# Two metaformer layers on one core: other orders between the fourth normalisation and the second gates, and four steps in other PSUM banks

**Trace summary.** The page is one execution under the profiler, slowest core; times in us unless marked ns, Lnnn a source line. Parts: engine busy times, 40 slices in busy tenths (PEclk is TensorE's granted clock), DMA queues, the critical chain, the costliest instruction groups (busy, mean ns, idle before and its releaser), DMA issues.

```text
span 300.5 us, 6447 instructions
## 1 busy us (share of the span) xinstructions
PE 274.8 (91%) x2472; PEld 141.0 (47%) x2472; DVE 157.0 (52%) x359; ACT 142.1 (47%) x225; POOL 33.4 (11%) x74
## 2 busy tenths in 40 slices
PE   5899999998888977999898999997989999999994
PEld 4464353365654445566344633352324444444672
DVE  3686968686542464275723254737343153344544
ACT  3632325236256662017632256435355666655672
POOL 5125555200045000000000000000000000000000
PEclk9999999999999998799999999999999999999998
DMA  7726768640000000000008990000007992530010
GB/s 191 262 77 179 229 185 240 168 200 0 2 0 1 2 1 2 2 0 0 2 12 181 206 176 0 3 0 2 0 10 148 227 201 59 111 67 2 0 37 21
DMA packets 11566, 24.09 MB, mean 80 GB/s; under 512 B 2192, under 2 KB 4400, under 8 KB 11408
## 3 DMA queue, kind: packets, MB, share of 16 engines
q1 hardware_dynamic: 9808, 19.19, 26.2%
q0 software_dynamic: 1328, 3.84, 5.2%
q10 hardware_dynamic: 400, 0.66, 0.8%
HBM read 14.73 MB, written 1.33 MB: 53 GB/s over the span
## 4 chain that ended last, share of the span: by engine, by line
PE 72%; DVE 11%; ACT 6%; DMA 4%; issue 4%; DVEq 1%; ACTq 1%; SPq 0%
PE PS L804 20%; PE PS L782 19%; PE PS L602 5%; PE PS L727 5%; PE PS L502 3%; PE PS L554 3%; PE PS L534 2%; PE PS L619 2%; DMA X<-x_in 2%; DMA moved<-gates_hbm 2%; PE PS L591 2%; PE PS L567 2%; PE PS L682 2%; DVE roots L1032 2%; PE PS L700 1%
## 5 line engine op out<-in xcount | busy, mean ns | idle before, releaser
L782 PE MATMUL PS<-N,late 64*64 64x512 f32 (+1 forms) x640 | 71.0, 550 | 1.1 <-DVE yraw L1233 0.6
L934 ACT ACTIVATE amp<-PS,late 128x1024 f32<-128x1024 f32 (+1 forms) x40 | 39.2, 1026 | 34.9 <-PE PS L782 34.9
L934 ACT ACTIVATE h<-PS,late 128x1024 f32<-128x1024 f32 (+1 forms) x40 | 39.2, 1026 | 34.9 <-PE PS L782 34.9
L782 PEld LDWEIGHTS PS<-N,late 64*64 64x64 f32 x640 | 26.0, 132 | 33.9 <-issue 32.9
L804 PE MATMUL PS<-h,late 64*64 64x512 f32 (+1 forms) x320 | 35.2, 550 | 2.6 <-DVE D L1293 1.4
L804 PE MATMUL PS<-amp,late 64*64 64x512 f32 (+1 forms) x320 | 35.0, 548 | 0.0
L1293 DVE SCALAR_TENSOR_TENSOR D<-PS,late,moved 128x512 f32<-128x512 f32 (+1 forms) x24 | 14.8, 657 | 34.5 <-PE PS L804 22.0
L1293 DVE SCALAR_TENSOR_TENSOR D<-PS,late,gB_odd 128x512 f32<-128x512 f32 x16 | 11.3, 745 | 29.4 <-PE PS L804 29.4
L1299 DVE TENSOR_TENSOR X<-D,X 128x512 f32<-128x512 f32 (+1 forms) x40 | 25.3, 633 | 2.1
L502 PE MATMUL PS<-X,early 128*128 128x384 f32 x48 | 19.5, 515 | 4.1 <-DMA X<-x_in 2.1
L804 PEld LDWEIGHTS PS<-h,late 64*64 64x64 f32 x320 | 13.4, 133 | 20.0 <-issue 16.0
(11 more groups left out here) (154 smaller groups left out, 297.0 us busy)
## 6 DMA issues: line engine op xcount, KB each, us to landing
gB_odd<-gates_hbm SPq DMA_DIRECT2D x4, 1024.0 KB, 17.3
moved<-amp SPq DMA_DIRECT2D x40, 96.0 KB, 3.3
moved<-amp POOLq DMA_DIRECT2D x35, 96.0 KB, 2.9
moved<-gates_hbm SPq DMA_DIRECT2D x4, 512.0 KB, 7.6
moved<-gates_hbm SPq DMA_DIRECT2D x2, 1024.0 KB, 9.9
late<-late_in SPq DMA_DIRECT2D x1, 1852.0 KB, 7.6
moved<-gates_hbm SPq DMA_DIRECT2D x4, 256.0 KB, 5.8
mix<-mix_in SPq DMA_DIRECT2D x1, 897.0 KB, 9.9
```

The source lines that it names most:

```text
L782: mm = pe.matmul(PS[64 * r:64 * r + 64, 2 * ring(n) + half, 0:w], L("w1")[rows, u:u + 64], N[rows, a:a + w], start=True, stop=True, skip_g ...
L934: act.activation(h2[n // 2 % 2][:, 2 * (n % 2):2 * (n % 2) + 2, 0:w], pair(ring(n), w), ACT.Gelu, bias=L("b1")[:, BLOCKS * g + b:BLOCKS * ...
```

**Old kernel.**

| | before |
|---|---|
| median of 3 runs | 303.43 us (303.15 to 306.9) |
| profiled execution | 302.38 us |
| its span, first to last instruction | 300.5 us |
| mean granted TensorE clock | 0.985 |
| busy share: TensorE / VectorE / ScalarE / GpSimd | 91% / 52% / 47% / 11% |
| DMA | 24.09 MB, mean 80 GB/s |

**Reference program.**

```python
x = x + _L0_conv_ref(_ln_c(x), ...)     # 1x1 conv, pair products of 32 channels, 1x1 conv
t = _to_tokens(x)
t = t + _L0_ffn_ref(_ln_t(t), ...)      # per image the best 2 of 8 experts (64 -> 128 -> 64), then a normalisation
x = _from_tokens(t, x)
x = x + _L1_conv_ref(_ln_c(x), w)       # 3x3 conv / 9
t = _to_tokens(x)
t = t + _L1_ffn_ref(_ln_t(t), ...)      # per pixel the best 2 of 8 experts (64 -> 256 -> 64), all 8 computed
x = _from_tokens(t, x)

# gates of the last part
gate_logits = xf @ Wg + bg
top_w, top_i = jax.lax.top_k(gate_logits, TOP_K)      # TOP_K = 2
top_w = jax.nn.softmax(top_w, axis=-1)
out = sum over e of  w_dense[:, e:e+1] * (gelu(xf @ W1[e] + b1[e]) @ W2[e] + b2[e])
```

**Change tried.** All of it lies between the centring of normalisation 3 and the second gates.

- Banks: chunk 2 of normalisation 3 uses bank 6 (it was bank 1, that of chunk 0). The first logits use bank 5 (it was 1). The second gates are turned in bank 7 in one piece, by one `turn_all 1` and one copy; they were three pieces in banks 7, 6, 7.
- Waits: `center 3 2` waits for all of `hidden0` where it waited for chunk 0's square and copy. `spread 2 3` waits also for normalisation 3's first half. `hidden 1` no longer waits for the first gate step; the first `down` does.
- TensorE: both `down0 3` stand ahead of `root 3 0`; `root 2 1` ahead of `spread 3 0`; `root 3 1` ahead of `spread 4 0`; `center 3 3` and `center 3 4` earlier; the fillers in one group of three twice; mixture steps are taken out ahead of `turn_all 0` and ahead of both late convolutions, four fewer ahead of the second logits.
- ScalarE: square and copy are steps of their own for some chunks.
- VectorE: `down0 3 1` ahead of `root 3 0`; `conv 2` ahead of the first team product; `root 4 1` ahead of the third; the second gates in one run.

```diff
@@ -139,8 +139,8 @@
...
-LOGIT_BANK = [1, 6]
-TURN_BANK = [7, 6, 7]
+LOGIT_BANK = [5, 6]
+TURN_BANK = [6, 7]
...
@@ -166,6 +166,8 @@
...
+    if (i, c) == (3, 2):
+        return GROUP_BANK[1]
...
@@ -188,11 +190,11 @@
...
-        center 3 0, center 3 1, center 3 2, down0 3 0, root 3 0, down0 3 1, unread 2, spread 3 0, spread 3 1, unread 2, spread 3 2, root 2 1, conv 0,
-        spread 2 3, spread 2 4, conv 1, center 4 0, spread 2 5, center 4 1, center 4 2, center 3 3, root 4 0, center 3 4, center 3 5, unread 1,
-        spread 4 0, spread 4 1, root 3 1, spread 4 2, logits 0 0, logits 0 1, mix 1, logits 0 2, mix 7, turn_all, mix 2, spread 3 3, spread 3 4, mix 1,
-        spread 3 5, mix 1, conv 2, mix 4, conv 3, mix 4, center 4 3, center 4 4, mix 2, center 4 5, mix 4, root 4 1, mix 6, spread 4 3, spread 4 4,
-        mix 4, spread 4 5, mix 2, logits 1 0, logits 1 1, logits 1 2, mix 10, turn 1 0, mix 6, turn 1 1, mix 4, turn 1 2, mix 102,
+        center 3 0, center 3 1, center 3 2, down0 3 0, down0 3 1, root 3 0, unread 3, root 2 1, spread 3 0, spread 3 1, spread 3 2, conv 0,
+        spread 2 3, spread 2 4, conv 1, center 4 0, spread 2 5, center 3 3, center 4 1, center 4 2, center 3 4, root 4 0, center 3 5, unread 3, root 3 1,
+        spread 4 0, spread 4 1, logits 0 0, spread 4 2, logits 0 1, mix 1, logits 0 2, mix 6, turn_all 0, mix 1, spread 3 3, spread 3 4, mix 1,
+        spread 3 5, mix 1, conv 2, mix 2, conv 3, mix 4, center 4 3, center 4 4, mix 2, center 4 5, mix 4, root 4 1, mix 6, spread 4 3, spread 4 4,
+        mix 4, spread 4 5, mix 2, logits 1 0, logits 1 1, logits 1 2, mix 8, turn_all 1, mix 118,
...
@@ -200,9 +202,9 @@
...
-        moments 3 0, moments 3 1, moments 3 2, root 3 0, moments 2 3, moments 2 4, moments 2 5, root 2 1, moments 4 0, moments 4 1, moments 4 2,
-        moments 3 3, root 4 0, moments 3 4, moments 3 5, root 3 1, table 1, mix 3, gate 0 2, mix 9, moments 4 3, moments 4 4, moments 4 5, mix 13,
-        gate 1 2, mix 55,
+        moments 3 0, square 3 1, square 3 2, copy 3 1, copy 3 2, moments 2 3, root 3 0, moments 2 4, moments 2 5, root 2 1, moments 4 0, square 3 3,
+        moments 4 1, square 4 2, copy 4 2, copy 3 3, root 4 0, moments 3 4, moments 3 5, root 3 1, table 1, mix 3, gate 0 2, mix 7, moments 4 3, moments 4 4,
+        moments 4 5, mix 10, gate 1 2, mix 60,
...
@@ -211,10 +213,10 @@
...
-        spread 1 3, spread 1 4, spread 1 5, router, down0 0 1, down0 1 1, root 2 0, spread 2 0, spread 2 1, spread 2 2, down0 2 1, root 3 0, down0 3 1, spread 3 0, spread 3 1, spread 3 2, root 2 1, conv 0, spread 2 3,
-        spread 2 4, conv 1, spread 2 5, root 4 0, spread 4 0, spread 4 1, spread 4 2, root 3 1, gate 0 0, gate 0 1, gate 0 2, gate 0 3, turn_all,
-        spread 3 3, spread 3 4, spread 3 5, mix 1, conv 2, conv 3, mix 2, root 4 1, spread 4 3, spread 4 4, mix 1, spread 4 5, gate 1 0, gate 1 1, mix 1,
-        gate 1 2, gate 1 3, mix 1, turn 1 0, mix 1, turn 1 1, turn 1 2, mix 13,
+        spread 1 3, spread 1 4, spread 1 5, router, down0 0 1, down0 1 1, root 2 0, spread 2 0, spread 2 1, spread 2 2, down0 2 1, down0 3 1, root 3 0, spread 3 0, spread 3 1, spread 3 2, root 2 1, conv 0, spread 2 3,
+        spread 2 4, conv 1, spread 2 5, root 4 0, spread 4 0, spread 4 1, spread 4 2, root 3 1, gate 0 0, gate 0 1, gate 0 2, gate 0 3, turn_all 0,
+        spread 3 3, spread 3 4, spread 3 5, conv 2, mix 1, conv 3, mix 1, root 4 1, mix 1, spread 4 3, spread 4 4, spread 4 5, mix 1, gate 1 0, gate 1 1,
+        gate 1 2, gate 1 3, mix 1, turn_all 1, mix 15,
...
@@ -496,7 +498,9 @@
                             pe.wait_ge(x3_done, PAIRS)
                     if k < 2 and i > 2:
                         pe.wait_ge(LN[i - 1]["normed"], GCH * g + k + 2)
-                    if k == 2:
+                    if (i, c) == (3, 2):
+                        pe.wait_ge(f0_act, 4 * PAIRS)
+                    elif k == 2:
                         pe.wait_ge(LN[i]["squared"], c - 1)
                         pe.wait_ge(LN[i]["copied"], c - 1)
                 pe.matmul(psum(ln_bank(i, c)), E("center"), X[:, chunk(c)], start=True, stop=True).then_inc(LN[i]["centered"], 1)
...
@@ -545,6 +549,8 @@
                 pe.wait_ge(LN[i]["inverted"], b + 1)
                 if i != 2:
                     pe.wait_ge(LN[i]["copied"], cs[-1] + 1)
+                if (i, c) == (2, GCH):
+                    pe.wait_ge(LN[3]["normed"], GCH)
                 if i == 3 and c >= GCH:
                     pe.wait_ge(gT_done, 3)
                 k = same_bank(i, c)
...
@@ -735,33 +741,24 @@
 
                 pe.wait_ge(late_ld, 16)
                 pe.wait_ge(x3_done, PAIRS // GROUPS * (g + 1))
-                pe.wait_ge(LN[4]["normed"], GCH * (g + 1) if g else max(2, k + 1))
+                pe.wait_ge(LN[4]["normed"], GCH * (g + 1) if g else k + 1)
                 for t in tiles(GCH * g + k):
                     n = 2 * (t - GTILES * g)
                     mm = pe.matmul(PS[:, LOGIT_BANK[g], EXP * n:EXP * (n + 2)], N[:, t * TILE:(t + 1) * TILE], L("wg"), start=True, stop=True)
                 if k == GCH - 1:
                     mm.then_inc(lg_mm, 1)
 
-            def turn_all():
-
-                pe.wait_ge(gt, GT_ALL)
-                pe.wait_ge(LN[3]["copied"], NCH)
+            def turn_all(g):
+
+                pe.wait_ge(gt, GT_ALL * (g + 1))
+                if g == 0:
+                    pe.wait_ge(LN[3]["copied"], NCH)
+                else:
+                    pe.wait_ge(LN[4]["normed"], NCH)
                 for t in range(GTILES):
-                    mm = pe.matmul(PS[32 * (t % 3):32 * (t % 3) + 32, GROUP_BANK[1], t // 3 * TILE:(t // 3 + 1) * TILE],
+                    mm = pe.matmul(PS[32 * (t % 3):32 * (t % 3) + 32, TURN_BANK[g], t // 3 * TILE:(t // 3 + 1) * TILE],
                                    gw_flat[:, 2 * EXP * t:2 * EXP * (t + 2)], E("ident"), start=True, stop=True, skip_group_check=True)
                 mm.then_inc(gT_mm, 3)
-
-            def turn(g, q):
-
-                pe.wait_ge(gt, GT_ALL * (g + 1))
-                if q == 2:
-                    pe.wait_ge(gT_done, 3 * g + 1)
-                for k in range(3):
-                    t = 3 * q + k
-                    mm = pe.matmul(PS[32 * k:32 * k + 32, TURN_BANK[q], 0:TILE], gw_flat[:, 2 * EXP * t:2 * EXP * (t + 2)], E("ident"),
-                                   start=True, stop=True, skip_group_check=True)
-                mm.then_inc(gT_mm, 1)
-
 
             def hidden(q, g, b):
                 n = (TEAMS * q + g) * BLOCKS + b
...
@@ -771,7 +768,6 @@
...
-                        pe.wait_ge(gt, GT_LOGITS)
...
@@ -794,6 +790,7 @@
...
+                        pe.wait_ge(gt, GT_LOGITS)
...
@@ -836,8 +833,17 @@
                     act.wait_ge(f0_res, images_for(c))
                     act.activation(cols(Q, c), cols(D, c), ACT.Square).then_inc(LN[2]["squared"], 1)
                     return
+                square(i, c)
+                copy(i, c)
+
+            def square(i, c):
+
                 act.wait_ge(LN[i]["centered"], c + 1)
                 act.activation(cols(Q, c), psum(ln_bank(i, c)), ACT.Square).then_inc(LN[i]["squared"], 1)
+
+            def copy(i, c):
+
+                act.wait_ge(LN[i]["centered"], c + 1)
                 act.activation(cols(D, c), psum(ln_bank(i, c)), ACT.Copy).then_inc(LN[i]["copied"], 1)
 
             def root_(i, b):
...
@@ -1263,18 +1269,12 @@
                     then(ve.tensor_tensor(gw[:, :, :], gw[:, :, :], key[:, :, :], ALU.add), gt)
                     assert step[gt.name] == GT_ALL * (g + 1)
 
-            def turn_all():
-
-                ve.wait_ge(gT_mm, 3)
-                ve.tensor_copy(gT[:, :, :], PS[0:96, GROUP_BANK[1], 0:3 * TILE].rearrange("p (q n) -> p q n", q=3)).then_inc(gT_done, 3)
-
-            def turn(g, q):
-
-                n = 3 * g + q
-                if g and q == 0:
+            def turn_all(g):
+
+                if g:
                     ve.wait_ge(gates_out[0], 48)
-                ve.wait_ge(gT_mm, n + 1)
-                ve.tensor_copy(gT[:, q, :], PS[0:96, TURN_BANK[q], 0:TILE]).then_inc(gT_done, 1)
+                ve.wait_ge(gT_mm, 3 * (g + 1))
+                ve.tensor_copy(gT[:, :, :], PS[0:96, TURN_BANK[g], 0:3 * TILE].rearrange("p (q n) -> p q n", q=3)).then_inc(gT_done, 3)
 
             def down(q, g, b):
...
```

More of the change, by code:

```diff
@@ L810, in _ @@
                     "route_picks": route_picks, "weights": weights, "bias": bias, "unread": unread, "warm": warm, "hidden0": hidden0,
-                    "down0": down0, "conv": conv, "logits": logits, "turn": turn, "turn_all": turn_all, "hidden": hidden,
+                    "down0": down0, "conv": conv, "logits": logits, "turn_all": turn_all, "hidden": hidden,
                     "down": down}
@@ L935, in hidden @@
                                bias=L("b1")[:, BLOCKS * g + b:BLOCKS * g + b + 1]).then_inc(f1_act, 1)
```

(4 more changed lines are left out.)

**Forecast.** TensorE was taken as the bound, with 9.9 us of waits and 3.4 us of slow clock to win between 108 and 223 us. Terms 5.1, 0.4, 1.4, 0.2, 2.1, 1.1 and 0.4 gave 10.7 us: 292.7 us, range 290.0 to 297.0.

**Outcome.** Run time went down by 3.2%.

The changed kernel takes 293.31 us (median of 10 runs, 290.71 to 294.63), beside 304.99 us for the kernel before in the same series (300.52 to 309.9, 10 runs). The ratio is 0.968, 95% interval 0.964 to 0.973: faster by 3.2%. Every ratio here leaves out the runs that lie over 1.5% above the fastest run of their kernel in that series, so it is not quite the quotient of the medians. The medians lie 11.7 us apart, but that of the kernel before stood at 303.43 us when the forecast was made from it. Its profiled execution took 292.25 us, span 290.4, where 302.38 and 300.5 stood before: 10.1 us less, forecast 10.7.

A forecast was written before the change was run, and what follows sets the result against it.

The forecast's parts named there:

- the start: Normalisation 3 through conv 0: conv 0 starts 4.2 us earlier and takes 0.9 us less at full clock, 5.1 us.
- The gate load: First down of team 1: conv 3 and hidden 5 cover the gates' transfers, so its 1.4 us wait goes.
- The second gates' position: Second gates in one block behind team product 3, mixture steps meanwhile: the turn's 2.1 us wait goes, 0.5 us to spare.
- the wait at 223.37 us: End of the changed stretch: the 1.1 us wait was for the third turned piece's copy and goes.
- the clock's fall is absent: Slow clock from 117 to 124 us, costing 3.4 us, is taken as gone because the gaps before it shrink.
- rival (a): The clock falls all the same and costs 3.4 us again: 7.3 us won, 296.1 us; chance 0.14.
- my sum without the clock: Whole changed stretch: the 10.7 us forecast less 3.4 us for the clock's fall, 7.3 us.
- the 0.4 us for broken pairs: Mixture-step pairs behind other work take 1.88 us instead of 1.72; fewer such places win 0.4 us, an estimate.
- The 0.4 us of the middle: First gates: logits in bank 5 spare hidden 1 a 0.6 us wait, the gelu wait grows 0.5 to 0.7; net 0.4.

The follow-up runs named there:

- fitted fillers: Changed kernel with one filler of 448 columns instead of three of 128 ahead of root 3 1, and one of 192 ahead of the first logits: 291.31 us.
- the second profile: Profile of the changed kernel run once more, nothing changed: 293.4 us median, ratio 0.964; its profiled span was 293.2 us.
- the gap filled: Kernel before with three filler matmuls of 256 columns in TensorE's 1.8 us gap: 300.99 us beside 303.58, ratio 0.989.
- the old middle: Changed kernel with the old order from conv 1 to the logits on TensorE and ScalarE: 291.44 us; with a 448-column filler too, 291.38 us.
- the turn in three pieces: Changed kernel with the second gates turned in three pieces again, mixture steps between, the first where the whole turn stood: 293.06 us.
- hidden 0 first: Changed kernel with hidden 0 ahead of the second logits instead of behind them: 292.87 us, ratio 0.962.

**Why the prediction was right, and which steps were not.**

The total came out (292.7 forecast, 293.3 measured), with two of its terms wrong in opposite ways. That they nearly cancel is luck.

**Right, with its size:** the start by its waits and by conv 0, 5.1 us forecast and 5.6 in the trace, 4.5 when run alone; of the 5.6 us, 3.1 are there only where the old start has its fall, and undone from the changed kernel it gave 2.4. The gate load, 1.4 us: from turn_all 0 to the end of conv 3 the kernel before took 19.68 us, and the one with fitted fillers 15.57 with three mixture steps (2.6 us) fewer, so 1.5 us. The second gates' position, and that the wait at 223.37 was for the third turned piece: in the changed kernel and with three early pieces it is gone. No run took the second gates' order back by itself, so their 2.1 us rest on the list of waits.

**Wrong: "the clock's fall is absent", the 3.4 us.** It went from its old place, 117 us, and came in a new one, 137 to 143 us, in every one of the seven profiles that have the changed middle order and no larger fillers. The median of the mean granted clock is 0.984 and 0.986 in the two series of the changed kernel, and 0.985 to 0.989 for the kernel before. This is rival (a), which I gave 0.14, with the reason that no gap behind 124 us had brought the clock down; the reason read the old order's gaps, and the new fall comes with a single wait of 0.4 us between 124 us and it, and TensorE busy through it. By the rule of the Trainium skill that I set beside that rival (TensorE: Matmul & The Clock Gate, the depth-cycling section), frequent short idles between groups of matmuls can make the clock swing. The trace agrees with it in that no long gap was needed; frequent idles it does not show, as one wait of 0.4 us is all that is listed. Rival (a) deserved more than 0.14. Why it cost so little in the profile: part of the slow stretch lay beside VectorE's gates and took the place of the 0.55 us wait for the gelu; the 1.6 us lost in those 4 us leave the stretch 1.0 us longer than with fitted fillers, which has no fall (103.75 against 102.7 us). A longer fall costs more: the 10 us of the second profile left the stretch at 106.8 us.

**Wrong: the size of the waits.** Without any fall, the stretch to the ninth pair takes 112.0 us with the gap filled and 102.7 with the fitted fillers: 9.3 us by waits and order, where my sum without the clock is 7.3. The term that was too small is the wait itself. A listed wait counts from the modelled end of the last matmul, and the next could have been issued before that end. TensorE's timeline of the kernel before at the second turn:

```profile
206.14 1.93 PE L782 MATMUL PS<-N,late 64*64 64x512 f32 x16
210.14 0.42 PE L761 MATMUL PS<-early,yraw 128*32 128x128 f32 x6 [2.07 <-DVE yraw L1263]
```

Sixteen such matmuls take 1.93 us to their end, and the next group follows 1.72 us behind their start. The stall is 210.14 - 207.86 = 2.28 us, not 2.07: 0.2 us more. The wait at 223.37 us is longer by the same 0.2 us. Between the two kernels without a fall this makes most of the account: the listed waits go from 8.4 us (eleven) to 1.9 us (five), 6.5 us; the matmuls that nobody reads take 2.9 us in the one and 2.35 in the other, by their starts, 0.6 us; six waits fewer at 0.2 us are 1.3 us. That is 8.4 us of the 9.3 measured. The other 0.9 us is spread over the groups of work themselves (mixture, centrings, spreads), which also is where the 0.4 us for broken pairs belongs; no run parts it further. Part of all this is in the start: conv 0 began 9.5 us behind the first centring, where the prediction has 9.95 (108.05 to 118.0).

**Left at nothing without a reason: what the new middle order does to the clock.** The 0.4 us of the middle were bank 5's alone; the order itself moves nothing by its waits, as forecast (the first gate step starts 16.7 us behind conv 1, 16.65 before). But it makes the fall the rule, and the kernel with the old middle is 1.7 us (within a series, with a filler) to 1.9 us (between series) faster; what the middle wins is bank 5's.

**A better version.** The changed kernel with the old middle (291.44), or with fitted fillers (291.31), has the lowest median of those run, about 2 us under the change. Each was timed in another series than the changed kernel, and their ratios to the kernel before, 0.966 (0.962 to 0.970) and 0.968 (0.961 to 0.975), do not separate them from its 0.964 to 0.968; what speaks for them is how little the runs overlap, and the turn in three pieces, 1.7 us slower than the fitted fillers in one series.

**Open:** what exactly brings the clock down at the gates. Order and fillers change how often, and no run separates by which property. Open too is why it fell behind the two gaps at 117 us in one profile and not in another with the same gaps. Nor was the fastest state reached, hidden 0 first with the clock held (its two runs at 289.4), since fillers and that order were not run together.

**What to carry to other kernels.**

Read a removed wait as the distance between starts, not as the listed idle: the two measured so here were worth 0.2 us more. Treat a slow clock as a cost that can move: a stretch without it under the old order says nothing of the new one, so its return elsewhere is a case with a real chance; and look at the mean clock of many runs, not at one profile. Fit the big cover over the long transfer (a convolution over the gate load), and run each piece of a bundle of orders alone: one of those here cost 1.7 us or more.

**What the runs showed of the hardware.**

The granted clock fell to 1.2 GHz while TensorE was busy without a gap, with one wait of 0.4 us in the 16 us ahead (140.8 to 144.2 us in the changed kernel), and stayed up behind waits of 1.3 and 1.8 us close together in one profile of two with them. One kernel ran at 289.4 us with a clock of 1.000 and at 293.8 with 0.985. Three matmuls of 256 columns that nobody reads, in a gap of 1.8 us, made the kernel before 2.6 us faster. A TensorE wait listed as 2.07 us is 2.28 us of stall by the starts of the matmuls.
